# Two heads in the partition halves for the attention scores, wide value evictions and plain fp32 main products

## The edit

The partition halves of the scores now hold two heads (u and u+3) of one window, and the strip's softmax runs in three units of 392 elements instead of two halves of 588. Values are evicted with the tokens of two windows on 128 partitions, two copies per strip. The attention output is computed from 49-row halves with 32-column weights, 48 products instead of 24. The products over the 128 main channels are one plain fp32 product each in place of three f32r passes; the split of the main activations and of the attention output's main channels goes. Projection moves one slot closer, into the slot of the attention output; the order of all engines' work in a slot is rewritten; the convolution's weights are held for two images.

```diff
-LAG_STATS, LAG_NORM, LAG_SCORES, LAG_OUT, LAG_PROJ, LAG_CONV, LAG_TAIL = -10, -1, 1, 2, 3, 11, 12
+LAG_STATS, LAG_NORM, LAG_SCORES, LAG_OUT, LAG_CONV, LAG_TAIL = -10, -1, 1, 2, 11, 12
...
-                terms = ((wmh[:, wc], rhs_m), (wml[:, wc], rhs_m), (wmh[:, wc], rhs_ml),
-                         (wth[:, wc], rhs_t), (wtl[:, wc], rhs_t))
+                terms = ((wm[:, wc], rhs_m), (wth[:, wc], rhs_t), (wtl[:, wc], rhs_t))
...
-                p, c0, col = 32 * (3 if hd == 5 else hd % 3), (pair * 2 + w) * L, (hd // 3 * 4 + pair) * L
-                return mm(psS[64 * w:64 * w + L, hd % 3, col:col + L], q[p:p + 32, r % 2, c0:c0 + L],
+                p = 32 * (3 if hd == 5 else hd % 3)
+                p0, c0 = 64 * (hd // 3), w * L
+                return mm(psS[p0:p0 + L, hd % 3, c0:c0 + L], q[p:p + 32, r % 2, c0:c0 + L],
                           k[p:p + 32, r % 2, c0:c0 + L], start=True, stop=True)
...
-                for w in range(2):
-                    wi = pair * 2 + w
-                    for q in range(3):
-                        out = psO[64 * (q % 2):64 * (q % 2) + 64, q // 2, wi * L:wi * L + L]
-                        p0 = (q * 2 + w) * L
-                        last = mm(out, V[:, r % 2, wi, q, :], PT[:, pair % 2, p0:p0 + L],
-                                  start=True, stop=True)
+                for pair in range(PAIRS):
+                    for top in range(2):
+                        hd = u + 3 * top
+                        o0, c0 = 32 * (hd % 4), (hd // 4) * (TOK // 2) + pair * L
+                        for w in range(2):
+                            last = mm(psO[o0:o0 + 32, w, c0:c0 + L], V[64 * w:64 * w + L, r % 2, pair, 32 * hd:32 * hd + 32],
+                                      PT[64 * w:64 * w + L, u, (2 * pair + top) * L:(2 * pair + top + 1) * L],
+                                      start=True, stop=True)
                 last.then_inc(av_done, 1)
...
-                for w in range(2):
-                    for odd in range(2):
-                        src = psR[64 * w:64 * w + 64, place(n, r, 3 + i), 0:2 * CH].rearrange(
-                            "p (a q e d) -> p a q e d", a=2, q=3, e=2)[:, :, :, odd, :]
-                        dst = V[64 * odd:64 * odd + 64, r % 2, 4 * i + w:4 * i + w + 3:2, :,
-                                32 * odd:32 * odd + 32]
-                        A(dst, src, ACT.Copy).then_inc(v_out, 1)
...
+                A(V[:, r % 2, 2 * i:2 * i + 2, :].rearrange("p a c -> p (a c)"), psR[:, place(n, r, 3 + i), 0:2 * CH],
+                  ACT.Copy).then_inc(v_out, 1)
...
-            def low(n, r):
-
-                g = gidx(n, r)
-
-                pool.wait_ge(high, upto(2, g, 1))
-                TT(tok(xml[:, r % 2, :]), wt(nm[:, :]), tok(xmh[:, r % 2, :].bitcast(f32)), ALU.subtract).then_inc(low_m, 1)
...
-                row = int(r == STRIPS - 1)
-                table = BM[:, row, 0:1, :].to_broadcast([128, 2, HEADS * L]) if h == 0 else BM[:, row, :, :]
-                for h0, h1, c0 in ((0, 3, 2 * h * L), (3, 6, (4 + 2 * h) * L)):
-                    out, tab = (v[:, :, h0 * L:h1 * L].rearrange("p a (s j) -> p a s j", j=L)
-                                for v in (sT[:, h, :, :], table))
-                    src = psS[:, 0:h1 - h0, c0:c0 + 2 * L].rearrange("p s (a j) -> p a s j", a=2)
-                    v_.tensor_tensor(out, src, tab, ALU.add).then_inc(biased, 1)
...
+                v_.tensor_tensor(sT[:, u, :], psS[:, u, 0:TOK], BM[:, int(r == STRIPS - 1), u, :],
+                                 ALU.add).then_inc(biased, 1)
...
-                if tl == 0:
-                    v_.tensor_tensor(oml[:, :], psO[:, 0, 0:TOK], omh[:, :].bitcast(f32), ALU.subtract).then_inc(o_low, 1)
-                    return
...
```

More of the change, by code:

```diff
@@ L45 @@
 MAIN_DRAIN, TAIL_DRAIN = 3, 2
-CONSTS = 8
+CONSTS = 11
 MAIN_STEP, TAIL_STEP = 2 * WS, 8
@@ L75, in swin_conv_kernel @@
         XN = WIN * WP
-        nm = sb("nm", [128, TOK])
+        xn = sb("xn", [128, 2, XN])
         nt = sb("nt", [TAIL, TOK])
-        xmh = sb("xmh", [128, 2, XN], f32r)
-        xml = sb("xml", [128, 2, XN], f32r)
         xts = sb("xts", [128, 2, XN], f32r)
@@ L86, in swin_conv_kernel @@
         kt = sb("kt", [TAIL, 2, TOK])
[L87 to L97, removed]
+        V = sb("V", [128, 2, PAIRS, CH])
+        sT = sb("sT", [128, UNITS, TOK])
+        mx = sb("mx", [128, UNITS, WIN])
+        sm = sb("sm", [128, UNITS, WIN])
+        rc = sb("rc", [128, UNITS, WIN])
+        P = sb("P", [128, 2, UNITS * WIN * 64])
+        PT = sb("PT", [128, UNITS, TOK])
+        om = sb("om", [128, TOK])
         ots = sb("ots", [128, TOK], f32r)
@@ L109, in swin_conv_kernel @@
         NWP = NW + CH + TAIL
-        wf = P[:, :, :].rearrange("p a b -> p (a b)")[:, 0:2 * NWP].rearrange("p (t c) -> p t c", t=2)
-        wmh = sb("wmh", [128, NW + CH + TAIL], f32r)
-        wml = sb("wml", [128, NW + CH + TAIL], f32r)
+        wf = P[:, :, :].rearrange("p a b -> p (a b)")[:, 0:NWP]
+        wm = sb("wm", [128, NW + CH + TAIL])
         wth = sb("wth", [128, NW + CH + TAIL], f32r)
@@ L181, in swin_conv_kernel @@
         high = sem("high")
-        low_m = sem("low_m")
         low_t = sem("low_t")
@@ L254, in x1tail, with attended, by_pair @@
             return grid(x1t, p0, p1, (n % 2) * (TAIL_ROWS * XW), TAIL_ROWS, r0, nr, c0, ncol)
+        def attended(tl):
+            p1, c0 = (128, 0) if tl == 0 else (64, TOK // 2)
+            return psO[0:p1, :, c0:c0 + TOK // 2].rearrange("p w (a i) -> p a w i", i=L)
+        def by_pair(v):
+            return v.rearrange("p (a w i) -> p a w i", w=2, i=L)
         def stage(t_img, r, lag):
@@ L408, in score, with scores @@
                           k[p:p + 32, r % 2, c0:c0 + L], start=True, stop=True)
-            def scores(n, r, h):
+            def scores(n, r):
                 g = gidx(n, r)
-                if h == 0:
-                    pe.wait_ge(biased, upto(4, g - 1, 4))
-                else:
[L417 to L431, removed]
@@ L433, in transpose_probs @@
-            def transpose_probs(n, r, pair):
-                g = gidx(n, r)
[L435 to L440, removed]
-                for q in range(3):
-                    c0 = (pair * HEADS + 2 * q) * 64
-                    last = nc.tensor.transpose(psT[:, 0, q * 128:q * 128 + 128],
+                pe.wait_ge(qk_out, upto(4, g, 4))
+                pe.wait_ge(biased, upto(3, g - 1, 3))
@@ new lines, in scores @@
+                for w in range(WIN):
+                    done = score(r, w, 2)
+                    if w == WIN - 1:
+                        done.then_inc(group_scored, 1)
+                    score(r, w, 0)
+                    score(r, w, 1)
+                for w in (0, 1):
+                    score(r, w, 3)
+                    score(r, w, 4)
+                pe.wait_ge(group_scored, g + 1)
+                for w in range(2, WIN):
+                    done = score(r, w, 3)
+                    if w == WIN - 1:
+                        done.then_inc(s_done, 1)
+                    done = score(r, w, 4)
+                    if w == WIN - 1:
+                        done.then_inc(s_done, 1)
+                    score(r, w - 2, 5)
@@ new lines, in scores, with transpose_probs @@
+                score(r, WIN - 2, 5)
+                score(r, WIN - 1, 5).then_inc(s_done, 1)
+            def transpose_probs(n, r, u):
+                g = gidx(n, r)
+                pe.wait_ge(probs, upto(3, g, u + 1))
+                if u:
+                    pe.wait_ge(pt_out, upto(3, g, u))
+                else:
+                    pe.wait_ge(pt_out, upto(3, g - 1, 3))
+                for pair in range(PAIRS):
+                    c0 = (u * WIN + 2 * pair) * 64
+                    last = nc.tensor.transpose(psT[:, 0, pair * 128:pair * 128 + 128],
@@ L489, in values @@
                     p = 2 * i + pr
-                    last = split5(psR[:, place(n, r, 3 + i), pr * CH:pr * CH + CH], slice(2 * CH, 3 * CH),
-                                  windows(xmh[:, r % 2, :], p), windows(xml[:, r % 2, :], p),
-                                  windows(xts[:, r % 2, :], p), False)
+                    last = mixed(psR[:, place(n, r, 3 + i), pr * CH:pr * CH + CH], slice(2 * CH, 3 * CH),
+                                 windows(xn[:, r % 2, :], p), windows(xts[:, r % 2, :], p), False)
                 last.then_inc(v_done, 1)
@@ L499, in project, with averages @@
                     pe.wait_ge(o_high, upto(2, g, 2))
-                    pe.wait_ge(o_low, upto(2, g, 2))
+                    pe.wait_ge(o_low, upto(1, g, 1))
                 c0 = NW + 128 * tl
-                split5(psO[:, tl, 0:TOK], slice(c0, c0 + 128), omh[:, :], oml[:, :], ots[:, :],
-                       True).then_inc(proj_done, 1)
-            def averages(k, n, i):
+                mixed(psO[:, tl, 0:TOK], slice(c0, c0 + 128), om[:, :], ots[:, :], True).then_inc(proj_done, 1)
+            def averages(k, n, i, s):
```

(90 more changed lines are left out.)

307 lines of the change are left out of this document (128 added, 179 removed).

## The computation

```python
# x: (64, 56, 56, 192) fp32; windows of 7x7 shifted by 3, 6 heads of 32
def _L0_conv_ref(x, qkv_w, qkv_b, proj_w, proj_b, rel_table):
    ...
    xs = jnp.roll(x, (-SHIFT, -SHIFT), axis=(1, 2))
    xw = xs.reshape(B, NWH, WS, NWW, WS, C).transpose(0, 1, 3, 2, 4, 5).reshape(B, NW, L, C)
    qkv = (xw @ qkv_w + qkv_b).reshape(B, NW, L, 3, NH, HD)
    q = qkv[:, :, :, 0] * HD ** (-0.5)
    k = qkv[:, :, :, 1]
    v = qkv[:, :, :, 2]
    attn = jnp.einsum('bwihd,bwjhd->bwhij', q, k)
    attn = attn + bias[None, None] + mask[None, :, None]
    attn = jax.nn.softmax(attn, axis=-1)
    out = jnp.einsum('bwhij,bwjhd->bwihd', attn, v).reshape(B, NW, L, C)
    out = out @ proj_w + proj_b
    ...
# _L1_conv_ref: a depthwise 3x3 convolution over 192 channels, plus a bias
# _gn: group norm, 32 groups
x = x + _L0_conv_ref(_gn(x), ...)
x = x + _L1_conv_ref(_gn(x), ...)
```

## The kernel as it stood

| what | value |
|---|---|
| time, median of 3 runs | 1116.45 us (1115.58 to 1127.83) |
| the profiled execution: span of its slowest core | 1116.8 us (cores 1107.0 to 1116.8) |
| TensorE matmul busy, instructions | 954.2 us (85%), 13200 |
| VectorE busy | 972.5 us (87%), 1721 |
| ScalarE busy | 863.0 us (77%), 1853 |
| GpSimd busy | 848.5 us (76%), 659 |
| chain that ended last | PE 29%, DVE 28%, POOL 24%, issue 9%, ACT 7%, DMA 2% |
| granted TensorE clock, the dies' medians | 0.933 and 0.934 of full speed |

### Profiler output for the unedited kernel

The page is one execution under the profiler, slowest core; times in us unless marked ns, Lnnn a source line. Parts: engine busy times, 40 slices in busy tenths (PEclk is TensorE's granted clock), DMA queues, the critical chain, the costliest instruction groups (busy, mean ns, idle before and its releaser), DMA issues.

```text
span 1116.8 us, 31907 instructions; the slowest of 8 cores (1107.0 to 1116.8 us)
## 1 busy us (share of the span) xinstructions
PE 954.2 (85%) x13200; PEld 828.4 (74%) x13200; DVE 972.5 (87%) x1721; ACT 863.0 (77%) x1853; POOL 848.5 (76%) x659
## 2 busy tenths in 40 slices
PE   1699999988988888989889888888889889888663
PEld 1588888877877777877788777777778778777542
DVE  3256778899999999999999998999999989988898
ACT  1577788789878887888878897788878888788542
POOL 1445554898879996898869887798869988698755
PEclk9999999899989999899979999899999999899667
DMA  7400002000030003000030002100000000000001
GB/s 203 109 2 2 2 7 83 16 24 25 10 109 24 25 25 103 21 25 10 25 109 25 17 25 73 46 25 24 25 18 21 24 25 11 22 24 25 23 36 74
DMA packets 13249, 42.49 MB, mean 38 GB/s; under 512 B 1840, under 2 KB 6576, under 8 KB 12208
## 3 DMA queue, kind: packets, MB, share of 16 engines
q1 hardware_dynamic: 11936, 39.00, 10.5%
q10 hardware_dynamic: 1168, 1.45, 0.5%
HBM read 20.71 MB, written 19.73 MB: 36 GB/s over the span
## 4 chain that ended last, share of the span: by engine, by line
PE 29%; DVE 28%; POOL 24%; issue 9%; ACT 7%; DMA 2%; ACTq 0%; POOLq 0%; SPq 0%; DVEq 0%
PE psR L387 13%; POOL yt L886 12%; DVE ym L1178 10%; POOL sT L850 6%; PE psO L460 4%; PE psO L387 4%; PE psT L443 4%; PE psS L407 3%; DVE mx L993 3%; DVE sT L987 3%; POOL xml L865 2%; DVE sm L1002 2%; POOL xts L873 2%; ACT V L678 1%; POOL P L858 1%
## 5 line engine op out<-in xcount | busy, mean ns | idle before, releaser
L886 POOL TENSOR_TENSOR yt<-yt,prod 128x448 f32<-128x448 f32 (+1 forms) x240 | 337.9, 1408 | 25.1 <-ACT prod L744 6.3
L1178 DVE SCALAR_TENSOR_TENSOR ym<-x1m,weff,ym 128x784 f32<-128x784 f32 (+1 forms) x248 | 348.9, 1408 | 3.8
L858 POOL TENSOR_TENSOR P<-P,rc 128x588 f32<-128x588 f32 x128 | 169.6, 1325 | 84.2 <-DVE rc L1011 81.2
L850 POOL TENSOR_TENSOR sT<-sT,mx 128x588 f32<-128x588 f32 x128 | 178.3, 1393 | 72.0 <-DVE mx L993 71.7
L460 PE MATMUL psO<-PT,V 128*64 128x49 f32 x3072 | 167.6, 234 | 31.7 <-ACT PT L697 28.8
L460 PEld LDWEIGHTS psO<-PT,V 128*64 128x64 f32 x3072 | 139.7, 139 | 69.9 <-ACT PT L697 32.2
L678 ACT ACTIVATE V<-psR 64x192 f32<-64x192 f32 x512 | 165.5, 323 | 16.2 <-PE psR L387 5.2
L443 PE MATMUL psT<-ident,P 128*128 128x128 f32 x768 | 142.3, 296 | 5.9 <-ACT PT L697 3.2
L744 ACT ACTIVATE prod<-x1t,weff 128x448 f32<-128x448 f32 (+1 forms) x240 | 135.6, 631 | 13.4 <-POOL yt L886 12.8
L686 ACT ACTIVATE P<-sT 128x588 f32<-128x588 f32 x128 | 90.6, 707 | 63.6 <-POOL sT L850 62.6
L387 PE MATMUL psR<-xmh,wmh 128*128 128x400 f32 x192 | 88.8, 463 | 59.1 <-POOL xts L873 50.8
(11 more groups left out here) (127 smaller groups left out, 2490.0 us busy)
## 6 DMA issues: line engine op xcount, KB each, us to landing
Xm<-in_x SPq DMA_DIRECT2D x7, 1568.0 KB, 8.0
out<-ym SPq DMA_DIRECT2D x24, 392.0 KB, 2.4
Xt<-in_x SPq DMA_DIRECT2D x16, 392.0 KB, 9.9
out<-yt SPq DMA_DIRECT2D x23, 224.0 KB, 2.0
out<-ym SPq DMA_DIRECT2D x7, 420.0 KB, 2.6
Xm<-in_x SPq DMA_DIRECT2D x2, 784.0 KB, 12.3
out<-yt SPq DMA_DIRECT2D x7, 140.0 KB, 1.8
out<-Xm SPq DMA_DIRECT2D x2, 224.0 KB, 2.7
```

The costliest lines, as they stand in the source:

```text
L850: TT(v, v, per_head(mx[:, h, :]), ALU.subtract).then_inc(centred, 1)
L858: TT(v, v, per_head(rc[:, h, :]), ALU.mult).then_inc(probs, 1)
L886: TT(acc, acc, product(q, i), ALU.add).then_inc(conv_p, 1)
L1178: v_.scalar_tensor_tensor(out=y, in0=v, scalar=weff[:, 0, tap:tap + 1], in1=y, op0=ALU.mult, op1=ALU.add).then_inc(conv_m, 1)
```

## A guess before measuring

VectorE was taken as the bound, busy 93.9 us in 100. 52 loaded strips gain 0.6 us each (31 us), the first twelve lose 6 us: 1116 - 25 = 1091 us; predicted 1090 us, 1052 to 1128.

## On the chip

Change in run time: +1.2%.

The changed kernel takes 1132.74 us (1129.68 to 1133.98): 1.0121 of the time before, 95% interval 1.007 to 1.0172. It was forecast at 1090 us, faster; it is slower by about 1.2%.

The account below looks back on a forecast made before the run.

Parts of the forecast that it names:

- half of the waits were to close: VectorE, steady stretch: about half of its 1.0 us of waits per strip closes, 0.5 us.
- The sum: Per loaded strip 0.5 us of VectorE's waits and 0.1 us of its work go; 1116 - 25 = 1091 us.
- ScalarE and GpSimd got lighter: Per strip ScalarE saves about 2 us (value evictions, a split) and GpSimd 1.3 us (xml), lying on VectorE's waits.
- The strips with convolution: The 52 loaded strips gain 0.6 us each, 31 us.
- The first twelve: The first twelve strips, without convolution, lean on TensorE and lose 12 x 0.5 = 6 us.
- VectorE as the bound: Steady stretch: VectorE bounds the kernel, busy 93.9 us in 100; per strip it works 14.8 us and waits 1.0 us.
- Its work was to fall by 0.1 us per strip: VectorE loses oml, 0.56 us; six reductions for four add 0.3 us, and a third reciprocal comes: some 0.1 us saved.
- TensorE's longer products: Plain fp32 product 0.67 us against 0.57 us for three f32r passes; about +0.5 us of TensorE per strip, to 14.7 us.
- The doubled attention products: Expected to overlap; if not, 48 more instructions, +1.9 us, TensorE 16.6 us per strip, about 1167 us; slower: 0.15.

## Looking back

### Why the prediction was wrong: half of the waits were to close, and they more than doubled

**The main cause.** The change made every engine's work shorter and put the small steps that close a group norm where three engines wait for one another. At the first norm, once per image, VectorE stands up to 4.4 us at the head of the slot for TensorE's group averages. At both norms VectorE stands 1.6 us more for the averages of the variance, and GpSimd 1.9 us at the power, with two product sums, the tail's low parts and the last normalisation queued behind it. The two strips at which the first norm closes take 37.3 us after, against 31.7 us before. With nothing left out and only these steps moved behind work that is ready (the mean behind the first sums, the variance behind a convolution tap, the power behind the product sums), the changed kernel took 1096.9 us, 0.9798 of the time before, in place of 1132.7 us, 1.0121. Moving the power alone gave 1111.0 us, 1.9 of these 3.2 points. The kernel before does not have this cost: without the wait for the averages it took 1119.0 us, 1.001 of its time.

The place in the order is not all of the 4.4 us. Where TensorE came to the averages in time, VectorE waited 0.3 us at the same place (11 of 48 such strips, six images on eight cores; the pair of strips 33.0 us in the mean); where TensorE had been idle for 1.0 to 2.0 us, waiting for GpSimd's normalised probabilities of the strip before, and its granted clock then fell to 0.50, the lower of its two levels, VectorE waited 4.1 to 4.4 us (31 of 48, the pair 36.9 us). The traces show this together; no run changed the clock or this idle time by itself.

**The step that failed.** The sum said that about half of VectorE's waits, 1.0 us per strip, would close, since ScalarE and GpSimd got lighter. VectorE's idle share was 6.45% of strips of 16.1 us before and 15.55% of strips of 16.5 us after: 1.0 us became 2.6 us per strip. Less work on the engines that one waits for did not shorten waits that the written order makes. The order was part of the change, and the sum gave it no price: the mean ahead of the sums on VectorE, the averages behind two QKV products on TensorE, and two of the three transposes of a strip in the slot of the softmax that they wait for, where it was one of four. TensorE's waits for GpSimd's normalised probabilities went from 1.6 to 59.4 us in 600 us.

By stages the sum failed twice. The strips with convolution were to gain 31 us and lost 18 us (between the first maxima of the scores of the 13th and the last strip 819.4 us before and 837.8 us after). The first twelve, without it, were to lose 6 us and gained 10 us (169.2 us before and 159.4 us after).

**VectorE as the bound: right before, void after.** It was busy 93.6% before and 84.5% after. Its work was to fall by 0.1 us per strip and fell by 1.1 us (93.55% of 16.11 us is 15.07 us, 84.45% of 16.54 us is 13.97 us). Four convolution taps per strip make most of that, 1.40 us each before and 1.18 to 1.22 us after, with the same shapes. An unremarkable strip gained about what the sum had hoped for and more: 14.1 to 14.4 us against 15.0 to 15.2 us. The forecast time itself, 1090 us, is near the 1096.9 us that the kernel takes once the norm steps are moved, but that is luck: there too VectorE idles 1.8 us of a strip and not 0.5 us, and it is its shorter work that makes up for that.

**TensorE's longer products: right in size, no part of the loss.** A plain fp32 product was to cost 0.1 us more than three f32r passes, and a QKV product takes 1.05 us against 0.95 us. The size came out in part by luck: it was worked out from 0.04 us for an attention instruction, while the row that it names has twelve in 0.67 us, which is 0.056 us each, or 0.05 us from start to start. With three f32r passes put back the kernel took 1134.7 us, 1.0141 of before, so TensorE's longer products are not what made it slower. Nor did TensorE's work grow by 0.5 us per strip, for the attention products got shorter by more: it was busy 14.4 us of a strip before and 14.1 us after.

**The doubled attention products: the way to the slower side that was named did not come.** They overlap. Before, twelve instructions of 49 columns and the step to the next work took 0.60 us, four times per strip; after, 32 take 0.49 us, three times: 1.5 us against 2.4 us per strip. The rows of the changed kernel's timeline:

```profile
632.03 0.55 PE L470 MATMUL psO<-PT,V 49*32 49x49 f32 x32
632.52 0.66 PE L453 MATMUL psT<-ident,P 128*128 128x128 f32 x4
```

The Trainium skill's page "TensorEngine Tiling (Array Packing)", section "Overview", says that the array can work as several independent tiles when contraction and output are small; this trace agrees, with 15 ns per instruction of 49 rows and 32 columns against 50 ns for one of 128 rows and 64 columns.

**A second cost, not in the prediction.** The low parts of the output now stand on VectorE ahead of the next strip's sums, and they wait for a chain of the last normalisation, a transpose, the attention product and two evictions: 36.5 us of waiting in 600 us, where the kernel before waited 9.1 us for the like. With the low parts left out the kernel took 1109.4 us, 0.9923 of before. The two strips of the first norm then still take 35.6 us, and other strips get shorter, so this is a cost beside the main one. Taking it out whole brought 2.0 points, less than the 3.2 of moving the norm's steps. How far the two overlap was not measured together. With the steps moved the strip of the first norm still takes 18.3 us, and there VectorE waits for the low parts of the output: 2.2 to 3.5 us in 31 of 48 such strips (the pair of strips 33.3 us), in all of which the clock stood at its lower level, and 0.1 us in 10 (31.3 us, as in the kernel before).

### What to carry to other kernels

When a change rewrites the order of work, look for the rare steps (a norm's closing, a statistic passed between engines) and ask of each where its answer is when its engine gets there: a 0.2 us instruction at the head of a queue stood there for up to 4.4 us and held up three engines. The same place cost 0.3 us when TensorE was in time, so look at it in several images and on several cores. A mean over the strips hides it; a table of the time of each strip, before and after, shows it at once. Where all engines become less busy and the time does not fall, look for waits in the written order before looking at the costs of instructions.

### What the runs showed of the hardware

One and the same convolution tap on VectorE took from 0.96 to 2.00 us in the kernel before. Two of its rows, and GpSimd's work at those times:

```profile
602.53 1.97 DVE L1178 SCALAR_TENSOR_TENSOR ym<-x1m,weff,ym 128x784 f32<-128x784 f32 x1
...
605.40 0.96 DVE L1178 SCALAR_TENSOR_TENSOR ym<-x1m,weff,ym 128x784 f32<-128x784 f32 x1
```

```profile
601.74 1.94 POOL L850 TENSOR_TENSOR sT<-sT,mx 128x588 f32<-128x588 f32 x1
603.64 3.74 POOL L886 TENSOR_TENSOR yt<-yt,prod 128x448 f32<-128x448 f32 x2
```

The long tap begins while GpSimd's subtraction runs; the subtraction ends at 603.68, and the tap 0.82 us later. Then GpSimd's pair of sums, begun while the tap runs, is itself slow (1.87 us each; a mean of 1.555 us before and 1.430 us after). The Trainium skill's page "SBUF — State Buffer", section "SBUF: two separate sides", says that a VectorE instruction with two inputs in SBUF and a GpSimd instruction that reads SBUF hold a shared port one at a time, whole instruction by whole instruction. These rows agree with it. Four taps per strip are some 0.8 us of the 1.1 us by which VectorE's work per strip fell, while GpSimd was busy 84.4% before and 77.0% after. That GpSimd's lower share is the reason was not tested by itself.

An idle time of TensorE can cost more than its length. After 1.85 us without a product, behind the slot of strip 5 that was shown, the granted clock was about half of full speed for some 3 us, the lower of its two levels (1.2 GHz of 2.4). It does not follow each time: of the 48 strips counted above three began with an idle time of 2.0 us, and the clock stayed at 1.00. The rows give the stretch and its length, the busy us of TensorE, its weight loads, VectorE, ScalarE and GpSimd with their counts, the clock, and the DMA share and GB/s:

```profile
634.70:636.50 1.80, 1.80 (x100) 1.64 (x96) 1.77 (x3) 1.80 (x5) 1.67 (x2) 1.00 0.04 9
638.40:641.40 3.00, 2.96 (x8) 1.92 (x8) 2.93 (x6) 0.50 (x1) 0.84 (x1) 0.51 0.34 134
641.90:644.10 2.20, 2.20 (x19) 1.50 (x9) 1.22 (x3) 2.20 (x6) 2.06 (x3) 1.00 0.00 0
```

The QKV product in that stretch took 2.1 us (639.34 to 641.45) against 1.05 us at the full clock, and it stands ahead of the attention product that the low parts of the output wait for.
